# Slot picks of 14 pairs as four 48-column products instead of four of 16 and four of 32 columns

### What does this kernel compute?

```python
x = layernorm(x + rwkv(x))                 # 32 sequences of 512 tokens
weights = (x @ router_w)[..., 0] + router_b[0]
k = int(0.125 * s)                         # 64
topv, topi = jax.lax.top_k(weights, k)
kc = k - 1
sel_idx = jnp.sort(topi[:, :kc], axis=1)
bidx = jnp.arange(b)[:, None]
x_sel = x[bidx, sel_idx]
pos_sel = position_ids[bidx, sel_idx]      # 4 rows of positions; for sequences past them the last row
w_sel = weights[bidx, sel_idx]
q = rope(heads(hn @ wq), pos_sel)          # cos and sin of pos_sel
kk = rope(heads(hn @ wk), pos_sel)
```

### Which lines change?

For pairs 2 to 15 token values and both halves of the table come in one product of 48 columns for each of the four blocks. Its moving operand is read in three runs of 16 columns that stand equally far apart: the pair's token values, the table's first half (stored once), and a copy of the table's second half that stands at the distance which this pair needs, hence 14 copies. Pairs 2 and 3 still make their second table products. Two VectorE copies in the recurrence's period 20 write the first half and the copies; token values and tables have another place in `halves`. PSUM's layout and `keep_values` stay as they were.

```diff
-        tok_halves = halves[:, OHS:OHS + B * TJ * 8].rearrange("p (b j a) -> p b j a", j=TJ, a=8)
-        trig_halves = halves[:, OHS + B * TJ * 8:OHS + B * TJ * 8 + MB * TJ * 32].rearrange("p (t a) -> p t a", a=32)
+        PICK = 16
+        TABLE = NP * PICK
+        PICK_ROW = 2 * TABLE - PICK
+        picked_rows = halves[:, OHS:OHS + TJ * PICK_ROW].rearrange("p (j w) -> p j w", j=TJ)
+        tok_halves = picked_rows[:, :, 0:TABLE].rearrange("p j (b a) -> p b j a", a=8)
+        trig_halves = halves[:, 14336 - MB * TJ * 32:14336].rearrange("p (t a) -> p t a", a=32)
+
+        def pick_of(n, j):
+            step = TABLE - PICK * n
+            at = OHS + PICK_ROW * j + PICK * n
+            return halves[:, at:at + 3 * step].rearrange("p (a b) -> p a b", b=step)[:, :, 0:PICK]
...
                 pe.wait_ge(oh_made, past)
+                pe.wait_ge(tables_copied, 1)
                 for n in range(first, past):
                     at_v = col + (PICK + 32 * tables_of(first)) * (n - first)
+                    shared = 2 * n >= MB - 1
                     for j in range(TJ):
-                        last = mm(ps[:, bank, at_v:at_v + 16], oh[:, n, j, :], tok_halves[:, 2 * n:2 * n + 2, j, :], start=(j == 0), stop=(j == TJ - 1))
-                    for h in range(tables_of(first)):
+                        values = pick_of(n, j) if shared else tok_halves[:, 2 * n:2 * n + 2, j, :]
+                        width = 3 * PICK if shared else PICK
+                        last = mm(ps[:, bank, at_v:at_v + width], oh[:, n, j, :], values, start=(j == 0), stop=(j == TJ - 1))
+                    for h in range(1 if shared else 0, tables_of(first)):
...
+            def tables_for_pairs():
+                table = trig_halves[:, (MB - 1) * TJ:MB * TJ, :].bitcast(fp32)
+                v.tensor_copy(picked_rows[:, :, TABLE:TABLE + PICK], table[:, :, 0:PICK])
+                copies = picked_rows[:, :, TABLE + PICK:PICK_ROW].rearrange("p j (n a) -> p j n a", a=PICK)
+                v.tensor_copy(copies, table[:, :, PICK:32].unsqueeze(2).to_broadcast([P, TJ, NP - 2, PICK])).then_inc(tables_copied, 1)
...
             def selection(n):
+                if n == 20:
+                    tables_for_pairs()
```

More of the change, by code:

```diff
@@ L314, in rwkv_then_selected_block_kernel @@
         toks_split = sem("toks_split")
+        tables_copied = sem("tables_copied")
         w_ready = sem("w_ready")
@@ L425, in last_periods @@
                 period(At(n // RING, n % RING))
-        PICK = 16
         def mask_bank(q):
```

### Where does the old version spend its time?

The page is one execution under the profiler, slowest core; times in us unless marked ns, Lnnn a source line. Parts: engine busy times, 40 slices in busy tenths (PEclk is TensorE's granted clock), DMA queues, the critical chain, the costliest instruction groups (busy, mean ns, idle before and its releaser), DMA issues. The chain is left out here.

```text
span 783.0 us, 13078 instructions
## 1 busy us (share of the span) xinstructions
PE 741.6 (95%) x4390; PEld 550.7 (70%) x4390; DVE 647.7 (83%) x1324; ACT 516.2 (66%) x983; POOL 511.7 (65%) x495
## 2 busy tenths in 40 slices
PE   7899999999999999999988999999999999999993
PEld 5466666666666666666556576777788777899993
DVE  6698998989989899899999987679956677568784
ACT  2677888888888888878766774757555766632120
POOL 1587887878878788787767667746737683532323
PEclk8999999999999999999999998979989999999998
DMA  8012524233242332422322211224001120000001
GB/s 231 5 40 61 155 68 134 67 106 95 67 134 69 108 94 73 130 68 88 113 68 68 68 47 36 90 81 141 16 14 48 49 82 2 1 2 28 28 15 41
DMA packets 37337, 55.40 MB, mean 71 GB/s; under 512 B 3360, under 2 KB 26528, under 8 KB 37280
## 3 DMA queue, kind: packets, MB, share of 16 engines
q1 hardware_dynamic: 34464, 46.28, 19.6%
q0 software_dynamic: 2816, 8.39, 3.6%
HBM read 35.78 MB, written 18.87 MB: 70 GB/s over the span
## 5 line engine op out<-in xcount | busy, mean ns | idle before, releaser
L793 PE MATMUL ps<-halves 128*128 128x512 f32 x558 | 239.1, 537 | 0.0
L788 PE MATMUL ps<-arena,wa 128*128 128x512 f32 x384 | 206.3, 620 | 15.6 <-DVE arena L1576 6.8
L793 PEld LDWEIGHTS ps<-halves 128*128 128x128 f32 x558 | 107.7, 193 | 100.6 <-issue 92.1
L808 PE MATMUL ps<-wa,arena 128*128 128x256 f32 x512 | 131.7, 380 | 0.0
L594 POOL TENSOR_TENSOR arena<-arena 128x1024 f32<-128x1024 f32 x32 | 76.2, 2382 | 79.7 <-issue 56.3
L578 POOL TENSOR_TENSOR arena<-arena 128x512 f32<-128x512 f32 x93 | 116.5, 1285 | 6.4 <-ACT halves L1200 6.4
L788 PEld LDWEIGHTS ps<-arena,wa 128*128 128x128 f32 x384 | 71.4, 194 | 45.3 <-POOL halves L579 14.2
L1544 DVE TENSOR_TENSOR_SCAN arena<-ewb,ps 128x511 f32<-128x511 f32 x64 | 74.5, 1206 | 30.6 <-ACT ps L1172 29.7
L808 PEld LDWEIGHTS ps<-wa,arena 128*128 128x128 f32 x512 | 87.3, 190 | 6.6
L585 POOL TENSOR_TENSOR arena<-arena 128x1024 f32<-128x1024 f32 x32 | 76.3, 2383 | 22.5 <-ACT arena L1186 22.5
L1571 DVE TENSOR_TENSOR_SCAN arena<-ewb,ps 128x511 f32<-128x511 f32 x64 | 74.1, 1200 | 0.0
(11 more groups left out here) (231 smaller groups left out, 1522.4 us busy)
## 6 DMA issues: line engine op xcount, KB each, us to landing
arena<-x_chan SPq DMA_DIRECT2D x32, 512.0 KB, 4.3
out<-arena SPq DMA_DIRECT2D x32, 512.0 KB, 3.2
arena<-x_chan SPq DMA_DIRECT2D x64, 127.8 KB, 3.4
wa<-w_attn SPq DMA_DIRECT2D x1, 1024.0 KB, 7.9
wa<-w_up SPq DMA_DIRECT2D x1, 1024.0 KB, 5.7
wa<-w_down SPq DMA_DIRECT2D x1, 1024.0 KB, 5.3
wqk<-w_qk SPq DMA_DIRECT2D x1, 512.0 KB, 5.2
wv<-w_v SPq DMA_DIRECT2D x1, 256.0 KB, 5.5
```

What stands on the lines that cost most here:

```text
L788: mm(bank[:, o, :], wa[:, m, 0, out_part], xm[s.par][:, m, :], start=True, stop=False)
L793: last = mm(bank[:, o, :], w[:, m, out_part], x[s.par], start=False, stop=(t == 2))
L808: last = mm(psY[:, j, :], gg[s.par][:, c, tokens], wa[:, 3, c, :], start=False, stop=(c == CC - 1))
```

### How long did it take before?

| | |
|---|---|
| time, median of 3 runs | 781.01 us (780.63 to 783.65) |
| profiled execution: its own time, its span | 784.69 us, 783.0 us |
| mean granted clock of TensorE | 0.965 |
| busy: TensorE, VectorE | 741.6 us (95%), 647.7 us (83%) |
| busy: ScalarE, GpSimd | 516.2 us (66%), 511.7 us (65%) |
| products with token values (L846), first and last start | 64, 463.8 and 592.6 us |
| products with tables (L850), first and last start | 80, 464.3 and 593.1 us |

### What did the forecast say?

The prediction took TensorE to bound the kernel where the picks stand. From 781.0 us it took 6.3 us for products and 2.5 us for the clock, and added 0.2 us for copies: 772.4 us, range 766.5 to 776.2 us.

### Did it help?

Change in run time: -0.85%.

| | before | after |
|---|---|---|
| time, median of 14 runs each | 781.28 us (778.47 to 786.26) | 775.16 us (768.90 to 779.35) |
| ratio of the times, 95% interval | | 0.9915 (0.9892 to 0.9938) |
| profiled execution: its own time, its span | 784.69 us, 783.0 us | 775.65 us, 773.9 us |
| mean granted clock of that execution | 0.965 | 0.974 |
| products in picks | 144 | 88 |

The kernel is 6.1 us shorter by the medians, 6.6 us by the ratio (4.8 to 8.4 us). The spans of the profiled pair lie 9.1 us apart, and not all of that is the change: the kernel before was caught in one of its longer executions, and executions of the kernel after the change alone spread over 10 us. Their times follow the clock that TensorE was granted, from 779.35 us at a mean of 0.970 to 768.90 us at 0.982.

What follows compares the result with a forecast made beforehand.

Steps and rivals of the forecast that it cites:

- A product costs the same at 48 columns: In the picks: products cost the pace of a weight load, 0.112 us each, so 48 columns cost about the same.
- 56 products at 0.112 us, 6.3 us, all on the path: In the picks: four products fewer from each of 14 pairs, 56 in all, shorten the kernel by 6.3 us.
- TensorE bounds every period with picks: In the attention stage: the chain of waits runs through the picks; periods take 14.03 us with them, 9.78 us without.
- The clock, 2.5 us within 0 to 8: Behind all five pick groups: low-clock stretches, some 23 us together, cost up to 11 us; ending part gains 2.5 us.
- Shorter groups of wider products: In the pick groups: these may end a part of the low-clock stretches behind them, counted as 2.5 us.
- periods without picks hold 1.00: In the attention stage: the granted clock stays at 1.00 without picks, but stands at 0.50 for about 3 us behind them.
- The copies, 0 to 0.3 us: Near 300 us: two added VectorE copies, the large one about 1.1 us, cost 0 to 0.3 us, as VectorE has waits.

### Why was the prediction nearly right, and which term was mis-sized?

The prediction was 772.4 us within 766.5 to 776.2 us, a gain of 8.6 us. Measured were 775.16 us, a gain of 6.1 us by the medians (6.6 us by the ratio, 4.8 to 8.4 us; 7.1 us by the means of 47 and 14 executions). The direction and the range held; the gain was put too high, by 1.5 to 2.5 us.

**The main cause.** The gain comes from the two late attention periods (those in which pairs 10 to 15 are picked): 24 products fewer stand there, at 0.11 us each, and the granted clock falls less often behind them. With these pairs alone picked as before, the kernel took 782.2 us, as much as without any change (ratio 1.0001, 0.9971 to 1.0030). With pairs 4 to 9 alone picked as before it took 774.1 us, no more than with the change whole (0.3 us less by the means, within 2.6 us less to 1.9 us more).

**A product costs the same at 48 columns.** This step held. The prediction put a 48-column product at the 0.11 us of one with 16 or 32 columns, and 24 of them took 2.59 us, 0.108 us each. When each group of 48-column products was issued twice, so that their number was again that of before, the gain was gone (783.0 us). When three of a pair's four products had 16 columns instead of 48 (which leaves out most of the table), the time stayed at 774.7 us. The number counts and the width doesn't, up to 48 columns. That it is the weight load which paces them is argued from the pace and not tried by a run: no run changed the load.

**56 products at 0.112 us, 6.3 us, all on the path.** This is the term that was mis-sized, and the step behind it, that TensorE bounds every period with picks, failed in the early ones. At an equal clock (the means brought to one mean granted clock by 6.4 us for each 0.01, a slope fitted within seven kernels' 117 executions) the kernel is 4.9 us shorter (3.9 to 5.8 us), 1.4 us less than the term. The prediction took the step from two periods late in the attention stage. In the early periods, with pairs 4 to 9, VectorE also selects tokens for the second part of the sequences. There the traces with and without these pairs' change compare directly, at the same mean clock of 0.95: with 24 products fewer TensorE was busy for 2.3 us less, but the stretch shrank from 35.92 to 34.71 us, by 1.2 us, and the other 1.1 us became waits, most of them for ScalarE at the end of a chain through VectorE. The chain of waits after the change runs through VectorE (rotation at L1812 and L1814, softmax at L1793 to L1797) and ScalarE from 497 us up to pair 2's scores. None of the picks is on it; one step, the 1.64 us from 509.14 us on, is a wait whose releaser the profile does not name:

```profile
507.79 0.69 DVE arena L1812
...
510.81 1.25 DVE ps L1793
...
513.32 1.22 DVE ewb L1797
...
520.85 0.73 PE ps L991 x30
```

The kernel before already gave a hint of it: its chain ran through both early groups of picks, but in the period right behind them it left TensorE for VectorE,

```profile
530.30 1.24 DVE ps L1768
```

and TensorE waited 1.51 us for the next scores. So the early periods gave 1.2 to 1.4 us instead of 2.7 us, and the difference is about the missing 1.4 us. The parts do not add up closely: at an equal clock the late products are worth 3.9 us (2.6 to 5.1 us) where their own time is 2.7 us, and the early ones 1.4 us (0.1 to 2.8 us), together 5.3 us without the first group, against 4.9 us for the whole change; the intervals allow it.

**The clock, 2.5 us within 0 to 8.** This was right in size, in part by luck: 2.5 us was a guess within a wide range, and no mechanism was given for how much of the low clock would go. The mean granted clock rose from 0.9726 (47 executions) to 0.9761 (14), and by the 6.4 us for each 0.01 that goes with it in these executions, that is 2.2 us (0.9 to 3.5 us). Where it comes from is told by the two late periods: with 48 products there, 28.0 to 30.1 us and a mean clock of 0.83 to 0.88 in four traced kernels; with 24, 23.2 us and a clock of 1.00 in two, and 26.2 us and 0.87 in a third. The prediction saw the clock's fall behind picks as a part of their price, which is what the run with the late pairs put back showed: 7.4 us for 24 products, where their own time is 2.7 us. "Shorter groups of wider products" was half right, as the width did nothing. And "periods without picks hold 1.00" was a wrong reading: in the kernel before the period from 559.79 to 574.74 us has no picks, and the clock fell in it, from 563 to 571 us, as TensorE came out of a wait for VectorE (the second row is one microsecond of it, clock 0.50):

```profile
563.17 0.39 PE L834 MATMUL ps<-ident,wseq 12*128 12x12 f32 x4 [1.05 <-DVE wseq L1685]
```

```profile
566.00:567.00 1.00, 1.00 (x9) 0.93 (x9) 0.88 (x2) 0.00 (x0) 0.75 (x1) 0.50 0.00 0
```

So removing picks could not take all of the low clock away, and in the traced execution after the change new low stretches from 522 and 535 us, behind waits of 1.87 us and of 1.42 and 0.96 us, offset some of the gain.

The Trainium skill, page "TensorE: Matmul & The Clock Gate", section "HAM oscillation — how this bites in real kernels", describes a clock that falls because the engine waits for data between short bursts. The falls behind TensorE's waits look like it, though the waits are for VectorE and ScalarE and not for data. But the clock also fell without any such wait: with the late pairs picked as before, TensorE was busy for all of the 4 us from 573 us on, 2.7 us of them with picks in close succession, and the clock fell about 1 us behind them.

```profile
573.00:577.00 4.00, 4.00 (x41) 3.97 (x40) 3.59 (x3) 1.28 (x5) 2.31 (x3) 1.00 0.02 4
```

**The copies, 0 to 0.3 us.** Nothing contradicts it: with the copies, the new addresses and the added wait, but picks as before, the ratio was 0.9999 (0.9971 to 1.0026), and at an equal clock the difference was 0.0 us, with 1.0 us either way. The large copy was put at 1.1 us from a 1,024-element operation on PSUM; it took 0.67 us, from SBUF to SBUF. The Trainium skill, page "VectorE: DVE Perf Modes", section "Why PSUM operands drop a tier", says that an fp32 operation with an operand in PSUM runs in the single mode and that only SBUF operands allow the doubled one; 0.67 us for 896 elements against 1.22 us for 1,024 agree, though the two operations differ in more than their place.

What stays open: why the clock falls behind one group and not behind another in the same kernel, and whether the waits at 520 and 533 us caused the falls right behind them. At an equal number of products halving their columns left the mean clock where it was, so columns alone don't decide it. The first group (pairs 0 to 3), which lost 8 of 48 products, was not tried by itself.

### What carries over to other kernels?

Price products of few columns by their number, and join them wherever they share the stationary operand; here 24 products were worth 7.4 us in two periods that TensorE bounds, with the clock that fell behind them, and nothing to be seen in two where VectorE was next in line. Before a saving is multiplied by its count, read each place by itself: which wait ends last there once the engine is shorter, and which clock what follows runs at. Where executions spread by more than the effect, compare their times at an equal mean clock as well, and don't read the clock's gain from one pair of traces.

### What did the runs show of the hardware?

- TensorE's clock fell to 0.50 with the engine fully busy. In one trace picks of 16 and 32 columns at 0.112 us each filled 2.7 of the 4 us ahead, with no wait in them (clock 1.00 over 573 to 577 us, 0.84 over the next microsecond, 0.50 behind it). In others it fell right behind waits of 1 to 2 us. Of the seven traced executions the four with 48 products in the two late periods all had low clock there, and of the three with 24 only one.
- The same kernel was granted a mean clock of 0.970 to 0.984 in different executions, and its times lay between 779.35 and 768.90 us.
- A 48-column product that reads three runs of 16 columns cost no more than one of 16 columns: 0.108 us each over 24 of them with the runs 64 to 96 columns apart, and 0.11 us each over four with the runs 224 columns apart (464.98 us after the change; the next products start 0.45 us later).
- A VectorE copy of 896 elements that broadcasts its source took 0.67 us, while the copy of 64 elements ahead of it took 0.92 us.
